# A decoder layer's recurrence: ScalarE copies each block's sum out of its bank, and the product with z reads the copy four scans later

**Trace summary.** The page is one execution under the profiler, slowest core; times in us unless marked ns, Lnnn a source line. Parts: engine busy times, 40 slices in busy tenths (PEclk is TensorE's granted clock), DMA queues, the critical chain, the costliest instruction groups (busy, mean ns, idle before and its releaser), DMA issues. The chain is left out here.

```text
span 760.2 us, 10520 instructions
## 1 busy us (share of the span) xinstructions
PE 642.7 (85%) x3166; PEld 406.6 (53%) x3166; DVE 592.7 (78%) x1040; ACT 438.4 (58%) x790; POOL 475.6 (63%) x393
## 2 busy tenths in 40 slices
PE   7779778996599875578886999999999989799991
PEld 5333213351134310145444899989998964588860
DVE  6787889899998999998887777677797866444328
ACT  3576797697997888757673454545454331344420
POOL 4079689888998999999762333323444446156540
PEclk9899887998689985588999999999999999899997
DMA  7093244426144445844025843534342132445318
GB/s 190 22 215 71 61 97 111 111 63 152 26 102 100 112 111 127 231 110 105 11 83 146 254 141 116 184 120 144 120 142 93 47 112 84 129 152 161 113 39 296
DMA packets 61621, 91.35 MB, mean 120 GB/s; under 512 B 13589, under 2 KB 46552, under 8 KB 61566
## 3 DMA queue, kind: packets, MB, share of 16 engines
q1 hardware_dynamic: 52190, 76.19, 38.0%
q0 software_dynamic: 3936, 8.72, 3.1%
q10 hardware_dynamic: 5440, 5.77, 2.3%
HBM read 36.54 MB, written 22.62 MB: 78 GB/s over the span
## 5 line engine op out<-in xcount | busy, mean ns | idle before, releaser
L610 DVE TENSOR_TENSOR_SCAN h<-ps,hlast,b_in 128x512 f32<-128x512 f32 x256 | 306.3, 1261 | 9.5 <-ACT ps L501 8.3
L305 POOL TENSOR_TENSOR b_in<-rep,b_rep 128x1024 f32<-128x1024 f32 x126 | 294.4, 2359 | 28.9 <-DVE h L610 28.7
L501 ACT ACTIVATE ps<-rep,neg_a 128x512 f32<-128x512 f32 x256 | 171.3, 684 | 43.2 <-DVE h L610 42.4
L818 PE MATMUL ps<-h,pick 128*32 128x512 f32 x512 | 80.2, 705 | 39.7 <-DVE h L610 39.5
L651 PE MATMUL ps<-xnT,w_in 128*128 128x512 f32 x128 | 64.6, 653 | 9.9 <-ACT xnT L358 4.7
L1122 POOL DMA_INDIRECT rows_by_token<-yt,yrow x46 | 44.7, 972 | 43.7 <-issue 28.2
L1261 DVE TENSOR_TENSOR p_lo<-ps,p_hi 128x512 fp32r<-128x512 f32 x64 | 35.1, 592 | 36.1 <-ACT p_hi L1133 35.0
L1529 PE MATMUL ps<-v_hi,p_hi 128*128 128x256 f32 x208 | 59.9, 288 | 1.2 <-DVE x_res L1384 1.2
L818 PEld LDWEIGHTS ps<-h,pick 128*32 128x32 f32 x512 | 10.9, 115 | 91.5 <-DVE h L610 77.8
L1529 PE MATMUL ps<-v_lo,p_hi 128*128 128x256 f32 x208 | 58.4, 281 | 0.0
L1529 PE MATMUL ps<-v_hi,p_lo 128*128 128x256 f32 x208 | 58.2, 280 | 0.0
(11 more groups left out here) (269 smaller groups left out, 1372.1 us busy)
## 6 DMA issues: line engine op xcount, KB each, us to landing
rep<-dt_u SPq DMA_DIRECT2D x248, 128.0 KB, 2.4
mask_sb<-in_mask_BxSxS_ik_dram SPq DMA_DIRECT2D x16, 800.5 KB, 4.6
xt<-rows_by_block SPq DMA_DIRECT2D x23, 258.0 KB
rows_by_block<-pad SPq DMA_DIRECT2D x4, 1032.0 KB, 9.3
rows_by_token<-pad ACTq DMA_DIRECT2D x4, 1024.0 KB, 6.1
yb<-rows_by_token SPq DMA_DIRECT2D x4, 512.0 KB, 6.3
w_exp<-L_ffn_expert_gate_w_dram SPq DMA_DIRECT2D x15, 128.0 KB
w_exp<-n_L_ffn_expert_up_w_dram SPq DMA_DIRECT2D x15, 128.0 KB
```

Source lines behind the costliest of these rows:

```text
L305: pool.tensor_tensor(b_in[:, (t - 1) % NB:(t - 1) % NB + 2, :], u_rep[:, n % 2, j - 1:j + 1, :], b_rep[q % 2][:, g, :].unsqueeze(1).to_bro ...
L501: act.activation(psA[:, t % NDA, :], dt_rep[:, n % 2, j, :], ACT.Exp, scale=neg_a[:, k:k + 1]).then_inc(exp_ready, 1)
L610: dve.tensor_tensor_scan(h[:, QC * (s % NH) + j, :], psA[:, t % NDA, :], b_in[:, t % NB, :], hlast[:, k:k + 1], ALU.mult, ALU.add).then_in ...
L818: last = pe.matmul(psY[32 * j:32 * j + 32, :], pick[:, :], h[:, QC * (s % NH) + j, :], start=False, stop=(g == NG - 1))
```

**Timings so far.**

| what | value |
|---|---|
| median of 3 runs | 759.01 us |
| lowest and highest run | 758.87 and 760.02 us |
| span of the profiled execution | 760.2 us |
| VectorE busy over the span | 592.7 us, 78% |
| TensorE busy (matmuls) | 642.7 us, 85% |
| ScalarE busy | 438.4 us, 58% |
| GpSimd busy | 475.6 us, 63% |
| mean granted clock of TensorE | 0.910 of full speed |

**Task.**

```python
xz = x @ W_in
x_proj, z = jnp.split(xz, 2, axis=-1)
x_conv = silu(conv(x_proj) + conv_b)
dt_in, B_ssm = jnp.split(x_conv @ W_x, 2, axis=-1)
dt = softplus(dt_in @ W_dt + b_dt)
A = -jnp.exp(A_log)
def step(h, inp):                       # over the 2048 tokens
    x_t, dt_t, B_t = inp
    dA = jnp.exp(dt_t[:, :, None] * A)
    h = h * dA + dt_t[:, :, None] * B_t[:, None, :] * x_t[:, :, None]
    return (h, h.sum(axis=2))
y = _ssm_scan(x_conv, dt, A, B_ssm)     # the sums over the 16 states
y = y + x_conv * D
y = y * silu(z)
x = x + y @ W_out
```

**Patch.** ScalarE copies the finished sum of a block from psY to a new buffer y_sum in SBUF, after the exponential of t = 16(n + 1) + 6. TensorE waits for this copy, and no longer for the product, before it starts the next block in psY. VectorE's product reads y_sum after scan 16(n + 1) + 6 instead of psY after scan 16(n + 1) + 2. The copy of a block also waits for the product of the block before, which reads the same buffer. The last of the 16 blocks still has its product read psY, after the last scan. The number of products and what they compute stay.

```diff
+Y_COPY, Y_GATE = 6, 6
...
+        y_sum = sb("y_sum", [P, CH])
...
 # ScalarE, after the exponential of scan t and the copy of the last states
+                if t % 16 == Y_COPY and t > 16:
+                    act.wait_ge(summed, NG * n)
+                    if n > 1:
+                        act.wait_ge(gated, n - 1)
+                    act.activation(y_sum[:, :], psY, ACT.Copy).then_inc(copied, 1)
...
 # VectorE
             def gate(n):
                 q, m = n // KM, n % KM
-                dve.wait_ge(summed, NG * (n + 1))
+                if n < KM * NQ - 1:
+                    dve.wait_ge(copied, n + 1)
+                else:
+                    dve.wait_ge(summed, NG * (n + 1))
...
-                dve.tensor_tensor(zs[q % 2][:, m, :], psY, zs[q % 2][:, m, :], ALU.mult).then_inc(gated, 1)
+                dve.tensor_tensor(zs[q % 2][:, m, :], y_sum[:, :] if n < KM * NQ - 1 else psY, zs[q % 2][:, m, :], ALU.mult).then_inc(gated, 1)
...
-                if t % 16 == 2 and t > 16:
+                if t % 16 == Y_GATE and t > 16:
                     gate(t // 16 - 1)
...
 # TensorE, add_states
                 if g == 0:
                     if n:
-                        pe.wait_ge(gated, n)
+                        pe.wait_ge(copied, n)
                     pe.matmul(psY, skip_d[:, n % KM, :], xc[n // KM % 2][:, n % KM, :], start=True, stop=False).then_inc(skipped, 1)
```

More of the change, by code:

```diff
@@ L188, in scan_block @@
         b_ready, exp_ready, scanned = sem("b_ready"), sem("exp_ready"), sem("scanned")
-        saved, skipped, summed, gated = sem("saved"), sem("skipped"), sem("summed"), sem("gated")
+        saved, skipped, summed, copied, gated = sem("saved"), sem("skipped"), sem("summed"), sem("y_copied"), sem("gated")
         proj_ps, x1_done = sem("proj_ps"), sem("x1_done")
```

**Outcome.** Slower: a run takes 1.6% more time than it did.

The kernel got slower: 770.64 us in the median (768.4 to 773.14, 4 runs) against 758.94 us before (757.03 to 760.02, 4 runs). The ratio is 1.0164, with a 95% interval of 1.0143 to 1.0186. The profiled execution after the change took 771.12 us with a span of 769.4 us.

A forecast was written before the change was run, and what follows sets the result against it. The prediction took VectorE to set the pace where the change acts, so its stalls count nearly whole: 759.0 - 15.1 + 5 = 748.9 us. It predicted 749.0 us, between 744 and 756.

The forecast's parts named there:

- VectorE sets the pace in the recurrence: In the recurrence, VectorE's 256 scans alone are busy 306.3 us; GpSimd and ScalarE lose time mostly by waiting for scans.
- the stalls for the late sum, 15.1 us, go: Before VectorE's products with z: of 16.0 us of stalls, only the last, 0.87 us, stays; 15.1 us go.
- the product stays at 0.67 us when it reads SBUF instead of the bank: VectorE's product with z: it stays on VectorE and takes 0.67 us, from SBUF instead of the bank.
- 5 us of the gain come back through ScalarE, GpSimd and TensorE: Put back: 3 us for ScalarE's late sums and copies, 1 us for GpSimd's b_in, 1 us for TensorE's projection and clock.
- The way to a slower kernel that I named: ScalarE's copies delay its evacuations; stalls return as exponential waits, half the 9 us of copies exposed: about 764 us; slower: 0.08.

**Why the prediction was wrong.**

The prediction was 749.0 us; the kernel took 770.64 us, 11.7 us more than before instead of 10 us less.

**That VectorE sets the pace in the recurrence: right.** The recurrence grew by 11.6 us, and the rest of the kernel did not grow (in the profiled executions it was 2.4 us shorter).

**That the stalls for the late sum, 15.1 us, go: right as far as it went.** VectorE's idle time before the products fell from 16.0 to 0.9 us.

**That the product stays at 0.67 us when it reads SBUF instead of the bank: wrong, and this is the main cause of the slowdown.** The fifteen products take 2.09 us each in the mean, 21.2 us more in all. Against that stand 15.1 us of stalls that went, of which 6.0 us came back elsewhere: 21.2 - 15.1 + 6.0 = 12.1 us, near the 11.7 us measured. With the product reading a PSUM bank again, and all else of the change kept, the products took 0.67 us and the kernel 1.0034 times the time before, instead of 1.0164 times. With only the operand moved to SBUF and the schedule left as it was, the kernel took 1.0177 times. The reason is GpSimd, which forms the scans' input from two SBUF tensors almost without a break: where GpSimd was idle the same product took 0.69 us, and where GpSimd was made to write its buffers without reading SBUF, thirteen of fifteen took about 0.67 us. Twelve of these thirteen had GpSimd idle beside them, and one ran wholly under a write. In the kernel after the change every one of the fifteen products ended about 0.55 us after the end of a GpSimd instruction. In the kernel before, the products with z never met this, for each had one operand in PSUM. But its trace shows the effect elsewhere, ahead of the recurrence, where VectorE forms dt from two SBUF operands of the same size (start us, duration us, instruction):

```profile
42.47 1.26 POOL L301 TENSOR_TENSOR b_in<-rep,b_rep 128x512 f32<-128x512 f32 x1 [1.15 <-DMA rep<-dt_u]
43.08 1.20 DVE L549 SCALAR_TENSOR_TENSOR dt_u<-dt_u 128x512 f32<-128x512 f32 x1 [1.55 <-ACT dt_u L464]
...
44.92 0.69 DVE L549 SCALAR_TENSOR_TENSOR dt_u<-dt_u 128x512 f32<-128x512 f32 x1
```

The same operation took 1.20 us beside GpSimd, ending at 44.28, 0.55 us after GpSimd did at 43.73, and 0.69 us beside an idle GpSimd. The price could thus have been read before the change. I costed the operation by its row from the bank and asked of the copy only what it costs ScalarE, not what it turns the product's operands into. The Trainium skill states the rule in SBUF — State Buffer, section "Who interferes with whom": a VectorE instruction with two SBUF inputs contends with a GpSimd instruction that reads SBUF, and not with one that only writes it. The traces here agree with the first half at every one of the fifteen products (2.09 us in the mean against 0.67 us), and with the second half at the one that ran under a write (0.67 us). A prediction that had used it would have put a wait of a part of 2.36 us, GpSimd's own time in the rows, on each product.

**That 5 us of the gain come back through ScalarE, GpSimd and TensorE: near the number in the measured kernel, but by luck.** Its products were long, which the forecast had not counted on. There the other waits grew by 6.0 us. With the product reading a bank, and so short, they grew by 13.3 us, and only 1.8 us of the 15.1 us were left. This term was too small by about 8 us for the kernel that I had in mind: with products of 0.67 us the kernel took 759.92 us, not 749. The traces show why at two places. Near the start, ScalarE loads a table (1.28 us), applies silu to 2048 columns (1.91 us) and loads a table again (1.28 us) between two exponentials. Before the change VectorE waited at this spot for the sum, just before it would have waited for ScalarE. The timeline there, before the change:

```profile
75.52 1.91 ACT L376 ACTIVATE xc<-xc 128x2048 f32<-128x2048 f32 x1
...
77.44 1.28 ACT L377 ACT_TABLE_LOAD   x1
77.98 0.69 DVE L560 TENSOR_TENSOR zs<-ps,zs 128x512 f32<-128x512 f32 x1 [3.00 <-PE ps L818]
...
78.74 0.69 ACT L501 ACTIVATE ps<-rep,neg_a 128x512 f32<-128x512 f32 x1
```

And after it:

```profile
78.31 1.28 ACT L379 ACT_TABLE_LOAD   x1
79.61 0.69 ACT L503 ACTIVATE ps<-rep,neg_a 128x512 f32<-128x512 f32 x1
...
80.43 2.46 DVE L620 TENSOR_TENSOR_SCAN h<-ps,hlast,b_in 128x512 f32<-128x512 f32 x2 [3.41 <-ACT hlast L507]
```

Counted from the same scan near the start of the recurrence (at 61.77 us before, 62.64 after), ScalarE's exponential comes after 16.97 us in both kernels. The 3.00 us wait for the sum became a 3.41 us wait for ScalarE. In the same way TensorE, not VectorE, was the late engine at the end of a chunk. In the kernel whose product reads a bank, VectorE came earlier there, and waited for the projection that its residual adds; the first residual:

```profile
152.59 1.99 PE L684 MATMUL ps<-w_out,zs 128*128 128x256 f32 x8
...
154.63 0.42 DVE L552 TENSOR_TENSOR x_res<-ps,x_res 128x256 f32<-128x256 f32 x1 [1.10 <-PE ps L684]
```

TensorE began that projection at 152.59 us, against 152.25 before the change, although VectorE no longer waited for the sum in front of it. A stall of VectorE for a late engine was here a sign that an engine was behind; to take away the wait at one place moved it to the next place where VectorE needs that engine. This was read from two of the six stalls that went and from the sum of the waits, and is not shown for the others; no run made ScalarE or TensorE faster to test it.

**The way to a slower kernel that I named (ScalarE's copies delay its evacuations, and the stalls return as waits for exponentials, 764 us) was not the main one that came.** The copies and the later product, with a short product, ended 0.34% above the time before, about 2.6 us (interval 0.19% to 0.49%), and VectorE's waits for exponentials grew only from 7.2 to 9.0 us. That a later product needs the copy shows in the kernel with the later product and no copy, which took 1.0167 times the time before, as TensorE waited 43.5 us for the bank.

**What to carry to other kernels.**

When a change moves an operand of a VectorE product from PSUM to SBUF, look at what GpSimd does at the same time: if it reads SBUF in a stream, the product waits for it, and the profile books the wait as busy time of VectorE, so it is to be found in the mean of the group and not among the waits. Before a stall is counted as gain, ask which engine was late and where VectorE needs that engine next; a wait that only moves there is worth nothing. A copy that frees a bank early can be needed for a later reader, but it turns that reader's operand into one in SBUF, so count what the reader then costs while GpSimd reads. No kernel here gained clearly from the copy; the one with a short product and the whole of GpSimd's work took 1.0034 times the time before.

**What the runs showed of the hardware that was not expected.**

- The same product, two SBUF operands of 128x512 f32: 0.66 to 0.69 us beside an idle GpSimd, 0.67 us in the one case that ran wholly under a GpSimd write, and 1.48 to 2.90 us beside a GpSimd that reads SBUF in instructions of 2.36 us (0.75 to 3.68 us where the product stood at its old place).
- Shorter GpSimd instructions do not bound the wait. With instructions of about 1.2 us the median product took 1.27 us, but the mean was 2.44 us and the longest took 5.78 us, until a row of GpSimd instructions was over; GpSimd can thus keep VectorE out over several of its instructions. With instructions of 2.36 us this was seen once, 3.68 us under two in a row. What decides whether VectorE gets in between two of them is open.
- GpSimd pays too where VectorE gets in: the pair of its instructions around such a product took 5.11 to 5.15 us instead of 4.70.
